# Attention steps reordered on all engines around early q and k products, with the second row maxima ahead of the first reciprocal

**Profiler page.** One profiled execution on the slowest core, in us unless ns is written; L12 is line 12 of the kernel. 1 busy time (PEld: TensorE's weight loads), 2 busy tenths in 40 slices (PEclk: granted clock), 3 DMA queues, 4 the chain that ended last, 5 costly groups with the idle time before them and its releaser, 6 DMA issues.

```text
span 381.0 us, 8626 instructions
## 1 busy us (share of the span) xinstructions
PE 316.5 (83%) x2898; PEld 220.4 (58%) x2898; DVE 268.4 (70%) x597; ACT 203.2 (53%) x334; POOL 212.4 (56%) x174
## 2 busy tenths in 40 slices
PE   0767788797979797647999999999999999999930
PEld 0545566675757575433566666766666666666620
DVE  3575588797979685898976989876666666666430
ACT  3337678887978686603455654444444444444320
POOL 6136578696968774313455556555555566655331
PEclk9969899999999898865999999999999999999995
DMA  7866376749484556892134324233333223233200
GB/s 246 268 196 116 128 161 234 171 165 223 142 194 158 175 146 167 293 337 65 56 86 85 56 34 64 49 58 60 59 59 60 53 48 58 46 56 52 36 6 0
DMA packets 29257, 44.40 MB, mean 117 GB/s; under 512 B 6592, under 2 KB 23104, under 8 KB 28832
## 3 DMA queue, kind: packets, MB, share of 16 engines
q1 hardware_dynamic: 21728, 34.38, 31.0%
q0 software_dynamic: 7488, 9.48, 15.6%
HBM read 29.06 MB, written 9.37 MB: 101 GB/s over the span
## 4 chain that ended last, share of the span: by engine, by line
DMA 41%; PE 21%; issue 11%; ACT 9%; SPq 8%; DVE 7%; POOL 1%; POOLq 1%; DVEq 0%; ACTq 0%
DMA out<-y_out,scatter_rows 17%; DMA out<-xn,scatter_rows 14%; PE ps L789 10%; DMA region_a<-region_q 8%; SPq L337 6%; PE ps L873 4%; ACT ffn_w_hi L450 3%; PE ps L839 2%; ACT region_w L451 2%; PE ps L837 2%; DMA constants<-in_consts 2%; ACT x2T L508 1%; PE ps L798 1%; SPq L351 1%; DMA region_x<-token_rows,gather_rows 1%
## 5 line engine op out<-in xcount | busy, mean ns | idle before, releaser
L789 PE MATMUL ps<-ffn_w_hi,xn 128*128 x312 | 100.8, 385 | 0.3 <-ACT xn L587 0.3
L744 POOL DMA_INDIRECT out<-y_out,scatter_rows x24 | 37.9, 1581 | 39.7 <-DMA out<-y_out,scatter_rows 15.8
L789 PE MATMUL ps<-ffn_w_lo,xn 128*128 x156 | 60.0, 385 | 0.0
L734 POOL DMA_INDIRECT region_x<-token_rows,gather_rows x39 | 41.7, 1070 | 32.1 <-DVE region_w L1538 11.1
L789 PE MATMUL ps<-ffn_w_hi,region_w 128*128 x312 | 57.5, 273 | 2.0 <-DVE region_w L1551 1.5
L652 POOL TENSOR_TENSOR ffn_w_lo<-region_w,ffn_w_hi 128x1024 f16<-128x1024 f32 x22 | 46.9, 2133 | 10.2 <-ACT region_w L451 10.2
L789 PEld LDWEIGHTS ps<-ffn_w_hi,xn 128*128 128x128 f16 x312 | 30.9, 99 | 34.2 <-issue 2.5
L1538 DVE SCALAR_TENSOR_TENSOR region_w<-ps,region_a 128x512 f32<-128x512 f32 x78 | 50.3, 686 | 0.0
L581 ACT ACTIVATE region_w<-ps 128x512 f16<-128x512 f32 x39 | 23.3, 596 | 48.6 <-PE ps L1035 48.5
L789 PE MATMUL ps<-ffn_w_lo,region_w 128*128 x156 | 42.5, 273 | 0.0
L1534 DVE COPY slot_gate<-region_x 128x1 f32 x39 | 6.0, 154 | 47.5 <-PE ps L789 47.0
(11 more groups left out here) (182 smaller groups left out, 724.3 us busy)
## 6 DMA issues: line engine op xcount, KB each, us to landing
region_w<-in_wffn SPq DMA_DIRECT2D x24, 512.0 KB, 4.6
region_a<-region_q SPq DMA_DIRECT2D x48, 128.0 KB, 3.4
region_a<-in_bffn SPq DMA_DIRECT2D x2, 1920.0 KB, 7.9
region_a<-in_y SPq DMA_DIRECT2D x8, 256.0 KB, 4.0
out<-region_x SPq DMA_DIRECT2D x8, 256.0 KB, 5.2
token_rows<-x2h SPq DMA_DIRECT2D x8, 256.0 KB
region_x<-in_x SPq DMA_DIRECT2D x1, 1792.0 KB, 10.8
region_a<-in_bffn SPq DMA_DIRECT2D x1, 1280.0 KB, 7.0
```

What stands on the lines that cost most here:

```text
L734: pool.indirect_dma_start(xg[q], None, table, bass.IndirectOffsetOnAxis(ap=idx_g[:, i:i + 1], axis=0),).then_inc(xg_in[q], 16)
L744: pool.indirect_dma_start(out_flat[0:known, :], bass.IndirectOffsetOnAxis(ap=idx_s[:, i:i + 1], axis=0), yo[place(i)], None, bounds_check= ...
L789: mm = pe.matmul(dst, left(a, k), right(c, k), start=(n == 0), stop=(n == 3 * kts - 1))
```

**Old kernel.**

| | before |
|---|---|
| median of 3 runs | 381.26 us |
| the profiled execution's own time | 382.78 us |
| its span in the trace | 381.0 us |
| granted TensorE clock, mean | 0.942 |
| busy TensorE / VectorE / ScalarE / GpSimd | 83% / 70% / 53% / 56% |

**Task.**

```python
def attention(x, y):                      # x, y: (8, 256, 256)
    q, k, v = heads(x @ Wq.T + bq), heads(y @ Wk.T + bk), heads(y @ Wv.T + bv)
    logits = einsum('bhqd,bhkd->bhqk', q, k) / sqrt(32) + causal
    ctx = einsum('bhqk,bhkd->bhqd', softmax(logits), v)
    return merge(ctx) @ Wo.T + bo

def moe(xt):                              # 2048 tokens
    topv, topi = top_k(xt @ Wg.T, 2)
    comb = one_hot(topi) weighted with softmax(topv)
    h = silu(xt @ W1 + b1) * (xt @ W2 + b2)
    return sum over experts of comb * (h @ W3 + b3)

x = x + tanh(g_xattn) * attention(layernorm(x), ctx_1024)
x = x + tanh(g_ffn) * moe(layernorm(x))
```

**Change tried.** The order of the calls in the `step` functions of all five queues is rewritten. TensorE takes q and k of b+1 directly after the second scores, and the second shift's transpose, the v product and the output product stand later. VectorE takes the second maxima ahead of the first reciprocal, and the second layer norm's normalization moves into the next step. SyncE issues the high parts of the stacks ahead of the second shift, and the low parts behind it. ScalarE's weight split becomes two calls.

```diff
@@ -329,10 +329,10 @@
                 sp.dma_start(region_w[:, buf * WE:(buf + 1) * WE],
                              wffn[bass.ds(c, 1)].rearrange("a p n -> (a p) n")).then_inc(w_in[buf], 16)
 
-            def stack(which, dst, b, q):
+            def stack(which, dst, b, q, parts=(HI, HI, LO)):
 
                 high_done, low_done, places = ((q_hi, q_st, (0, 2, 1)), (k_hi, k_st, (0, 1, 2)))[which]
-                for place, part in zip(places, (HI, HI, LO)):
+                for place, part in zip(places if parts[0] == HI else places[2:], parts):
                     sp.wait_ge(low_done if part == LO else high_done, b + 1)
                     sp.dma_start(dst[HD * place:HD * (place + 1), :, :].rearrange("p (a m) t -> p a (m t)", m=HG),
                                  qk_st[which][part][:, :, :].rearrange("p m t -> p (m t)"),
@@ -375,16 +375,18 @@
                     sp.wait_ge(yT_done, b + 1)
                     sp.dma_start(y_raw[q], y[bass.ds(b + 2, 1)].rearrange("a p n -> (a p) n"),
                                  ).then_inc(y_in[q], 16)
-                if has(b):
+                if final(b):
                     shift(b, 1, q)
-                if final(b):
                     return
                 if has(b + 1):
                     if begun(b * HG):
                         sp.wait_ge(t_mm, b * HG)
                     sp.sem_inc(stood_alone, 1)
-                    stack(0, q_stack[1 - q], b + 1, 1 - q)
-                    stack(1, k_stack[1 - q], b + 1, 1 - q)
+                    stack(0, q_stack[1 - q], b + 1, 1 - q, (HI, HI))
+                    stack(1, k_stack[1 - q], b + 1, 1 - q, (HI, HI))
+                    shift(b, 1, q)
+                    stack(0, q_stack[1 - q], b + 1, 1 - q, (LO,))
+                    stack(1, k_stack[1 - q], b + 1, 1 - q, (LO,))
                     sp.wait_ge(wlo_done, b * WC + 1)
                     load_chunk(b * WC + 3, 0)
                     sp.wait_ge(wlo_done, b * WC + 2)
@@ -440,15 +442,17 @@
                 act.activation(aw[HI][:, c, :, :].rearrange("p k d -> p (k d)"),
                                region_w[:, c * KT * D:(c + 1) * KT * D], ACT.Copy, scale=WS).then_inc(aw_hi, 1)
 
-            def split_chunk(b, buf):
+            def w_high(b, buf):
                 act.wait_ge(w_in[buf], (b + 1) * 16)
                 raw = region_w[:, buf * WE:(buf + 1) * WE]
+                high = act.activation(w_hl[HI][:, bass.ds((b * WC + buf) * WE, WE)], raw, ACT.Copy, scale=WS)
                 if final(b) and buf > 0:
-                    act.activation(w_hl[HI][:, bass.ds((b * WC + buf) * WE, WE)], raw, ACT.Copy,
-                                   scale=WS).then_inc(whi_done, 1)
-                    return
-                act.activation(w_hl[HI][:, bass.ds((b * WC + buf) * WE, WE)], raw, ACT.Copy, scale=WS)
-                act.activation(raw, raw, ACT.Copy, scale=WS).then_inc(whi_done, 1)
+                    high.then_inc(whi_done, 1)
+
+            def w_scale(b, buf):
+                raw = region_w[:, buf * WE:(buf + 1) * WE]
+                if not (final(b) and buf > 0):
+                    act.activation(raw, raw, ACT.Copy, scale=WS).then_inc(whi_done, 1)
 
             def x_high(n):
                 act.wait_ge(xn_done, n + 1)
@@ -535,32 +539,38 @@
                     v_out(b, q)
                 if has(b + 1):
                     y_high(b + 1, 1 - q, r + q)
-                if has(b):
-                    shift_out(b, 0)
-                    split_chunk(b, 0)
-                if has(b - 1):
+                w_high(b, 0)
+                shift_out(b, 0)
+                if has(b - 2):
+                    x2_high(b - 2)
+                w_scale(b, 0)
+                if final(b):
                     ctx_high(b - 1, 0)
-                if has(b - 2):
                     x2_turn_out(b - 2)
-                if has(b):
-                    split_chunk(b, 1)
-                    shift_out(b, 1)
+                w_high(b, 1)
+                w_scale(b, 1)
                 if has(b + 1):
                     qk_high(0, b + 1)
                 if has(b - 1) and not final(b):
-                    ctx_high(b - 1, 1)
+                    ctx_high(b - 1, 0)
                 if has(b + 1):
                     qk_high(1, b + 1)
-                if has(b):
-                    expo(b, 0)
-                    if final(b):
-                        gate_exp(0)
-                    expo(b, 1)
-                    split_chunk(b, 2)
+                if has(b - 2) and not final(b):
+                    x2_turn_out(b - 2)
+                shift_out(b, 1)
+                expo(b, 0)
+                if final(b):
+                    gate_exp(0)
+                if has(b - 1) and not final(b):
+                    ctx_high(b - 1, 1)
+                if not final(b):
+                    w_high(b, 2)
+                expo(b, 1)
+                if final(b):
+                    w_high(b, 2)
                 if has(b + 2):
                     x_high(b + 2)
-                if has(b - 1) and not final(b):
-                    x2_high(b - 1)
+                w_scale(b, 2)
 
             def gate_exp(part):
 
@@ -685,26 +695,26 @@
             def step(b, q, r):
                 if has(b + 1):
                     y_low(b + 1, 1 - q)
-                if has(b):
-                    w_low(b, 0)
-                if has(b - 1) and not final(b):
+                if final(b):
+                    x2_low(b - 2)
+                if has(b - 1):
+                    w_low(b - 1, 2)
+                if has(b - 2) and not final(b):
+                    x2_low(b - 2)
+                w_low(b, 0)
+                if final(b):
+                    return
+                if has(b - 1):
                     ctx_low(b - 1, 0)
-                if has(b) and not final(b):
-                    add_bo(b)
-                if has(b - 1) and not final(b):
+                w_low(b, 1)
+                add_bo(b)
+                if has(b - 1):
                     ctx_low(b - 1, 1)
-                if has(b) and not final(b):
-                    w_low(b, 1)
                 if has(b + 2):
                     rstd(b + 2, var1, ve1, rs1, rstd1)
-                if has(b - 1) and not final(b):
+                    x_low(b + 2)
+                if has(b - 1):
                     rstd(b - 1, var2, ve2, rs2, rstd2)
-                if has(b + 2):
-                    x_low(b + 2)
-                if has(b - 1) and not final(b):
-                    x2_low(b - 1)
-                if has(b) and not final(b):
-                    w_low(b, 2)
 
             steps(pool, step)
 
@@ -953,34 +963,30 @@
                     shift_turn(b, 0)
                     pe.wait_ge(max_done, b * HG + 1)
                     scores(b, 1, q)
-                if has(b - 2) and has(b):
+                if has(b + 1):
+                    q_mul(b + 1)
+                    k_mul(b + 1)
+                if has(b - 2):
                     r_turn(b - 2)
                 if has(b - 1):
                     mix(b - 1, 1, 1 - q)
-                if has(b - 2) and not has(b):
-                    r_turn(b - 2)
+                if final(b):
+                    r_mul(b - 2)
+                shift_turn(b, 1)
+                pe.wait_ge(max_done, b * HG + 2)
+                pe.wait_ge(shift_in[0], (b + 1) * 16)
+                scores_t(b, 0, q)
+                if has(b - 2) and not final(b):
+                    r_mul(b - 2)
+                if final(b):
+                    tile_ranks(0)
                 if has(b + 1):
-                    q_mul(b + 1)
-                if has(b - 2) and not final(b - 1):
-                    r_mul(b - 2)
-                if has(b):
-                    shift_turn(b, 1)
-                if has(b + 1):
-                    k_mul(b + 1)
-                if has(b):
-                    pe.wait_ge(max_done, b * HG + 2)
-                    pe.wait_ge(shift_in[0], (b + 1) * 16)
-                    scores_t(b, 0, q)
+                    v_mul(b + 1)
+                pe.wait_ge(shift_in[1], (b + 1) * 16)
+                pe.wait_ge(exp_done, b * HG + 1)
+                scores_t(b, 1, q)
                 if has(b - 1) and not final(b):
                     o_mul(b - 1)
-                if final(b):
-                    tile_ranks(0)
-                if has(b):
-                    pe.wait_ge(shift_in[1], (b + 1) * 16)
-                    pe.wait_ge(exp_done, b * HG + 1)
-                    scores_t(b, 1, q)
-                if has(b + 1):
-                    v_mul(b + 1)
 
             steps(pe, step)
 
@@ -1469,46 +1475,41 @@
                 dve.tensor_scalar(idx_g[:, cols], idx_f[:, cols], float(N - 1), None, ALU.min).then_inc(idx_done, 1)
 
             def step(b, q, r):
-                if has(b):
-                    maxima(b, 0)
+                maxima(b, 0)
+                if has(b - 2):
+                    norm(b - 2, xn2, mv2, rs2, rstd2, xn2_done, x2h_done)
```

(26 more changed lines are left out.)

**Predicted.** It took a chain through the second shift and the stacks, no full engine, to bound the steady steps; losses of 2.4 us in six steps, 1.0 in the first and 0.9 at the end gave 381.3 + 4.3 = 385.5 us, range 375.5 to 393.

**Effect.** Change in run time: +5.9%.

The kernel after takes 405.55 us (median of 4 runs, 402.79 to 409.86), the kernel before 382.32 us over the runs of the comparison (379.63 to 383.94): the ratio is 1.0591, with a 95% interval of 1.0488 to 1.0694. Each ratio in this document compares fast runs with fast runs, while the medians take all runs, so a ratio is not quite the quotient of two medians. The change costs 23.2 us. The forecast was 385.5 us, with a range up to 393: the side is right, the size is not.

The account below looks back on a forecast made before the run.

Parts of the forecast that it names:

- the forecast's sum: From a steady step's first maxima through shift issue, landing, scores, output product, residual and statistics: 110.5, or 111.5 with a later landing.
- Shift issue near 103.2: SyncE's issue of the second shift, behind its transpose and the second probability products; before the change it stood at 101.32.
- It will begin near 98.7, after a normalization, the copy of x and the maxima: VectorE's first reciprocal, which began at 95.30 before the change, starts later because the second maxima come first.
- An estimated 2.6 us to land: Time for the second shift's transfer, queued behind stacks and weight loads, before the last transposed scores can begin.
- The forecast's way to a faster kernel: The small shift lands promptly beside the stacks; six steps keep most of 0.8 us, about 377 us; faster by over 1%: 0.28.
- 1.3 us of scores, 1.3 of output product: TensorE's work behind the shift's landing in a steady step, ahead of 2.1 us of residual and statistics.
- The counted loss of 0.4 us a step: Six steps each lose this, 2.4 us in all, as the residual and statistics hold the next step's first maxima.
- The 1.0 us for the first step: Loss in the first step, whose second shift moves behind the k product.
- The 0.9 us for the end: Loss at the end, where routing waits for a normalization moved into the last step.
- The gain that was granted: Four of six stack issues leave the chain behind the second shift, 2.7 us; less a 1.9 us later shift, 0.8 a step.

**Why the prediction was right in its side and wrong in its size.**

The main cause of the 23.2 us is that the chain through the second shift (the small copy of the row maxima into the q stack, which the second transposed scores need) came to set the length of the step, with two new delays in it. The shift goes out late: the normalization of x2 (the second layer norm) was moved ahead of the second maxima, which the shift needs, to a place beside GpSimd's weight pass (the subtraction that makes the low half of a weight chunk), which holds it up, 2.54 us instead of 0.73. And the shift's landing, until then hidden, became the last thing that those scores wait for, 8.5 us in steps 1 to 6. With the shift's transpose, copy and transfer moved early and nothing else changed, the kernel took 395.62 us instead of 405.55; with GpSimd's pass also put behind the x2 subtraction, so that the normalization is short again, it took 386.80, against 382.3 before the change. With that second edit alone it took 405.78, no better than the change: as long as the landing is exposed, it hides what the normalization costs.

The forecast added up its step from the first maxima on (VectorE's row maxima of the step's first four heads): shift issue, landing, scores and output product, residual and statistics. The same sum, measured (us):

| | first maxima to shift issue | issue to the scores that need it | those scores to the next first maxima |
|---|---|---|---|
| forecast | 9.64 | 2.6 | 4.7 |
| step 1 | 10.69 | 2.88 | 4.83 |
| step 2 | 11.16 | 3.42 | 4.83 |
| step 3 | 11.16 | 5.80 | 7.11 |
| step 4 | 12.48 | 2.32 | 4.83 |
| step 5 | 11.32 | 2.85 | 4.83 |
| step 6 | 12.14 | 2.26 | 4.83 |
| six steps above the forecast | 11.1 | 3.9 | 3.1 |

The 18.1 us of the last line are more than the 13.7 us that these steps lost, as the forecast's sum ended 0.3 us ahead of the maxima of the kernel before in each step, and that kernel's step 6 was itself 2.4 us longer than its usual ones.

Point by point (the forecast's step has its first maxima at 93.56):

- "Shift issue near 103.2", 9.6 us behind the first maxima, is the term that failed most: the shift went out 10.7 to 12.5 us behind them, 11.1 us too late over six steps.
- The step that it failed by is "It will begin near 98.7, after a normalization, the copy of x and the maxima", which put VectorE's first reciprocal 5.1 us behind the step's first maxima. It began 6.5 us behind them (81.46 to 87.98). The normalization was counted at under 0.8 us, as such instructions took in the kernel before (four in 1.55 us at 107.30, with no weight pass of GpSimd beside them); it took 2.54. The forecast did not look at what GpSimd does at the new place. The order of the calls tells it: GpSimd's weight pass for the last chunk of the step before starts there. Five steps, 2 to 6, paid the 1.8 us. With the pass moved away and nothing else changed, the shift went out 9.7 to 10.1 us behind the first maxima in steps 3 to 6, close to the forecast. In steps 4 and 6 some of the delay is another: the shift waited 0.7 and 1.2 us behind the stacks in SyncE's queue.
- "An estimated 2.6 us to land" had no row behind it, and none of the kernel before shows that time. From the shift's issue to the scores that wait for it passed 2.3 to 5.8 us in steps 1 to 6 (in step 2 the issue itself took 1.72 us): near the estimate in four of them, which is luck, and 3.2 us over it in step 3. The forecast's way to a faster kernel, a shift that lands promptly, would not have been enough: steps 4 and 6, with landings of 2.3 us, are 19.6 and 19.2 us long. Before the change the same transfer had 3.7 us before those scores began, filled with the k product, the first transposed scores and the output product, and on ScalarE with the copies of q and k and the exponentials, so that no wait showed how long it takes. A transfer's time that no engine waits for can't be read from the waits; it shows only as a bound, here "at most 3.7".
- "1.3 us of scores, 1.3 of output product" assumed the granted clock of the steady steps, and came out in five steps. In step 3 TensorE idled, its clock fell to 0.50, and both took 4.6 us.
- That the second scores, the output product, the residual and the statistics would hold the next step's first maxima was right: those maxima begin at once behind the statistics in steps 2 to 7, and the residual waited 14.1 us for TensorE in six steps. The counted loss of 0.4 us a step, 2.4 in six, was 13.7.
- The 1.0 us for the first step came out at 1.1, in part by luck: its reason was the place behind the k product, and the 4.0 us that TensorE waited there for the shift's landing were no term of it. The 0.9 us for the end, where routing waits for the moved normalization, was right: the logits were copied out 6.9 us behind the last step's first maxima instead of 6.1, and to the first scatter the stretch grew by 1.2.
- The gain that was granted, four stack issues out from behind the shift, is real (the issues were counted 0.67 us apart, from the end of the shift's own issue at 102.04; from the first stack's issue at 102.17 it is 0.65, and 2.7 becomes 2.6): from step 1 on, no scores of the kernel after wait for a stack. It is worth nothing while the chain through the shift is longer.
- The part that gives the change its name, VectorE's second maxima ahead of its first reciprocal, is not the cause: with the reciprocal put back ahead and the rest of the change kept, the kernel took 405.75 us, with the shift going out as late as with the change (11.1 us behind the first maxima). And the new order still stands in the kernel that took 386.80.

Some of the profiled gap, 5.3 us behind the first scatter, comes from scatters that land late in that execution. Profiles of four of the kernels that keep the change's other parts show the stretch as long as before, 186.2 to 186.4 us, so the profiles do not tie it to the new order; what makes such scatters late was not tried. Also open is the rest of 4.5 us that is left with the shift early and GpSimd's pass moved, of which the profile puts 3.7 before the first scatter (173.96 against 170.27 us); there the first scores wait for the stacks again, 7.7 us in five steps. What sets the landing's time was not shown either. With the shift issued from ScalarE's queue instead of SyncE's the kernel took 403.04 us, and with GpSimd's pass moved as well 398.62, though that move alone took 405.78; no trace here explains that gain.

**What to carry to other kernels.**

Before an instruction is moved, read what the neighbouring engine does at its new place, and price it from a row in which that neighbour is busy in the same way: a normalization worth 0.73 us cost 2.54. A small transfer that nobody waits for has an unknown time; when the work between its issue and its use is taken away, take the whole old gap as its price: here 3.7 us, which covered five of six landings, while one took 5.8. And when one repair brings nothing, look for a second delay in the same chain before the theory is dropped: putting GpSimd's pass behind the x2 subtraction was worth 0 us alone and 8.8 us behind the other repair.

**What the runs showed of the hardware that was not expected.**

VectorE's normalization (two instructions from one float32 tile to another, both on-chip, with a column as scalar) takes 2.54 us while GpSimd runs an elementwise subtraction and 0.73 us while GpSimd waits. Of the two, the one that begins just behind the start of GpSimd's pass is held: in step 3 the first, begun at 83.19, took 0.40 us, and the second, begun at 83.52 against 83.35 for the pass, took 2.21 and ended behind it. With GpSimd's order swapped and nothing else changed it fell to 0.73 us in every such step. The Trainium skill, "SBUF — State Buffer", section "Who interferes with whom", says that VectorE's second pair of ports is GpSimd's only one, that operations like `tensor_scalar` can take both pairs, and that whoever comes first holds the pair for its whole instruction while the other blocks. The trace agrees: the held instruction began second and ended at 85.73, 0.15 us behind GpSimd's pass. The first shows no delay, though an earlier pass of GpSimd had 0.2 us left when it began. The second maxima of that step, which read from PSUM, kept their 1.21 us beside another pass of GpSimd (86.47 to 87.63).

A 2 KB transfer on a queue of its own took about as long as behind four others in the slowest step of each: 5.4 us from issue to use on ScalarE's queue, where the 16 DMA engines were 96% busy between, and 5.8 us on SyncE's, where they were 95% busy. The Trainium skill, "Trainium Kernel Development and Optimization", section "Key Constraints", says that transfers from all queues run on the same 16 engines and interleave, and that issuing from several queues saves only the time of issue; that agrees with these two landings, and with what the other queue brought here by itself, 403.04 us against 405.55.

TensorE's granted clock fell from 1.00 to 0.50 within one step after a stretch in which it was busy for 0.76 of 4.3 us, and the scores and the output product behind it took 4.6 us instead of 2.6. So the wait of 3.7 us for the shift cost some 2 us more behind it.
